# A fused layernorm, attention and LoRA layer: the LoRA adapter selection moved from behind the QKV projection to behind its third weight slab

## The edit

The loads of `a_all` and `bsl` are issued behind the load of slab 2 and not behind that of slab 47. The mask matmul runs behind the matmuls of slab 2, and ScalarE copies its result before its first eviction. VectorE's code is the same, its first wait now counts this earlier copy. The matmuls into `xa_ps` stay where they were, behind slab 47. All other edits adapt the semaphore counts to this order: `p2tm(ft)` is the count of TensorE behind slab `ft`.

```diff
@@ -335,24 +335,28 @@
             xnT_guard.__exit__(None, None, None)
             xaT_guard.__exit__(None, None, None)
             return nc
+        def p2tm(ft):
+            return p2_ten0 + ft + 1 + (1 if ft >= 3 else 0)
+
         @block.gpsimd
         def _(g):
             for ft in range(NQKV):
                 if ft >= 2:
-                    g.wait_ge(TEN.h, p2_ten0 + ft - 1)
+                    g.wait_ge(TEN.h, p2tm(ft - 2))
                 g.dma_start(out=wsl[ft % 2][:].rearrange("p (c f) -> p c f", f=P),
                             in_=wall[ft].rearrange("(c p) f -> p c f", p=P))\
                     .then_inc(WQ[ft % 2].h, 16)
                 WQ[ft % 2].n += 16
-            g.wait_ge(SCA.h, p1_trev_mark[NT - 1])
-            if taps:
-                g.wait_ge(SQ.h, tap_lnst_sq)
-            g.dma_start(out=a_all[:].rearrange("p (c a r) -> p c a r", c=CH, a=3),
-                        in_=ah_d.rearrange("c p a r -> p c a r")).then_inc(GQ.h, 16)
-            GQ.n += 16
-            for a in range(3):
-                g.dma_start(out=bsl[a][:], in_=bh_d[a]).then_inc(BS.h, 16)
-            BS.n += 3 * 16
+                if ft == 2:
+                    g.wait_ge(SCA.h, p1_trev_mark[NT - 1])
+                    if taps:
+                        g.wait_ge(SQ.h, tap_lnst_sq)
+                    g.dma_start(out=a_all[:].rearrange("p (c a r) -> p c a r", c=CH, a=3),
+                                in_=ah_d.rearrange("c p a r -> p c a r")).then_inc(GQ.h, 16)
+                    GQ.n += 16
+                    for a in range(3):
+                        g.dma_start(out=bsl[a][:], in_=bh_d[a]).then_inc(BS.h, 16)
+                    BS.n += 3 * 16
 
         with nc.sbuf_tensor("qsks", [P, TPC * 16], BF16, side="right") as qsks:
             with nc.psum_tensor("qk_ps0", [P, 512], F32) as qk_ps0, \
@@ -374,16 +378,16 @@
                             first, last = (r == 0), (r == 3)
                             bank = 2 * (j % 2)
                             if first and j >= 2:
-                                t.wait_ge(SCA.h, p2_sca0 + 2 * (j - 1))
+                                t.wait_ge(SCA.h, p2_sca0 + 1 + 2 * (j - 1))
                         else:
                             first = last = True
                             bank = 2 * (ft % 2)
                             if ft == 32:
-                                t.wait_ge(SCA.h, p2_sca0 + 14)
+                                t.wait_ge(SCA.h, p2_sca0 + 15)
                             elif ft == 33:
-                                t.wait_ge(SCA.h, p2_sca0 + 16)
+                                t.wait_ge(SCA.h, p2_sca0 + 17)
                             else:
-                                t.wait_ge(SCA.h, p2_sca0 + 16 + 2 * (ft - 33))
+                                t.wait_ge(SCA.h, p2_sca0 + 17 + 2 * (ft - 33))
                         for c in range(CH):
                             for half in range(2):
                                 mm = t.matmul(
@@ -393,10 +397,11 @@
                                     start=(first and c == 0), stop=(last and c == CH - 1))
                         mm.then_inc(TEN.h, 1)
                         TEN.n += 1
-                    t.wait_ge(VEC.h, p0b_mask_mark)
-                    t.matmul(ps_h[:], ones_r[:], h3b[:], start=True, stop=True)\
-                        .then_inc(TEN.h, 1)
-                    TEN.n += 1
+                        if ft == 2:
+                            t.wait_ge(VEC.h, p0b_mask_mark)
+                            t.matmul(ps_h[:], ones_r[:], h3b[:], start=True, stop=True)\
+                                .then_inc(TEN.h, 1)
+                            TEN.n += 1
                     t.wait_ge(VEC.h, p0_vec)
                     for c in range(CH):
                         for half in range(2):
@@ -407,15 +412,18 @@
                     mm.then_inc(TEN.h, 1)
                     TEN.n += 1
                 p2_ten_end = TEN.n
-                p0_ten = p2_ten0 + NQKV + 1
+                p0_ten = p2_ten0 + 4
                 assert p2_ten_end == p2_ten0 + NQKV + 2
 
                 @block.scalar
                 def _(s):
                     qv = qsks[:].rearrange("p (t cc) -> p t cc", cc=16)
                     vv = vall[:].rearrange("p (t cc) -> p t cc", cc=9)
+                    s.wait_ge(TEN.h, p0_ten)
+                    s.activation(hbc[:], ps_h[:], AF.Copy).then_inc(SCA.h, 1)
+                    SCA.n += 1
                     for j in range(NJ):
-                        s.wait_ge(TEN.h, p2_ten0 + 4 * j + 4)
+                        s.wait_ge(TEN.h, p2tm(4 * j + 3))
                         if j == 0:
                             s.wait_ge(VEC.h, p0b_mask_mark)
                         bank = 2 * (j % 2)
@@ -426,7 +434,7 @@
                                 .then_inc(SCA.h, 1)
                             SCA.n += 1
                     for ft in range(32, NQKV):
-                        s.wait_ge(TEN.h, p2_ten0 + ft + 1)
+                        s.wait_ge(TEN.h, p2tm(ft))
                         kv = ft - 32
                         j = kv % 8
                         bank = 2 * (ft % 2)
@@ -440,17 +448,13 @@
                             s.activation(dst, qk_ps[bank + half][:], AF.Identity,
                                          bias=bias).then_inc(SCA.h, 1)
                             SCA.n += 1
-                    s.wait_ge(TEN.h, p0_ten)
-                    s.activation(hbc[:], ps_h[:], AF.Copy).then_inc(SCA.h, 1)
-                    SCA.n += 1
-                    p0_sca = SCA.n
                     s.wait_ge(TEN.h, p2_ten_end)
                     for half in range(2):
                         s.activation(xaT[:, half * 512:(half + 1) * 512],
                                      xa_ps[half][:], AF.Copy).then_inc(SCA.h, 1)
                         SCA.n += 1
                 p2_sca_end = SCA.n
-                p0_sca = p2_sca0 + 49
+                p0_sca = p2_sca0 + 1
                 assert p2_sca_end == p2_sca0 + 51
 
                 @block.vector
@@ -548,9 +552,9 @@
                 for hh in range(32):
                     ft = NQKV + hh
                     if hh == 0:
-                        g.wait_ge(TEN.h, p2_ten0 + 47)
+                        g.wait_ge(TEN.h, p2tm(46))
                     elif hh == 1:
-                        g.wait_ge(TEN.h, p2_ten0 + 48)
+                        g.wait_ge(TEN.h, p2tm(47))
                     else:
                         g.wait_ge(TEN.h, p4_ten0 + hh - 1)
                     g.dma_start(out=wsl[ft % 2][:].rearrange("p (c f) -> p c f", f=P),
```

## The computation

```python
xn = _layernorm(x, axis=-1)                      # x: (2, 4096, 4096) f32
q = einsum('bse,edh->bsdh', xn, Wq) + bq         # 32 heads of 128
k = einsum('bse,edh->bsdh', xn, Wk) + bk         # 8 heads, repeated 4 times
v = einsum('bse,edh->bsdh', xn, Wv) + bv
scores = einsum('bsdh,bseh->bsde', q, k) / sqrt(128)
attn = softmax(scores, axis=-1)                  # (d, e) within one token
a = einsum('bsde,bseh->bsdh', attn, v)
y = einsum('bsd,od->bso', xn, weight) + bias
A, Bw = lora_A[adapter_idx], lora_B[adapter_idx] # one of 3 adapters, or none
lo = einsum('bsr,bor->bso', einsum('bsd,brd->bsr', xn, A), Bw)
return x + a.reshape(x.shape) + y + where(use_lora, lo, 0)
```

## The kernel as it stood

| what | value |
|---|---|
| timed runs, median (lowest to highest) | 1690.86 us (1689.55 to 1693.64) |
| profiled execution, its own time / span of its slowest core | 1684.93 us / 1683.3 us |
| spans of the 8 cores | 1677.3 to 1683.3 us |
| TensorE matmul busy | 1389.2 us (83%) |
| ScalarE / VectorE / GpSimd busy | 497.8 / 261.8 / 185.5 us |
| L389, QKV matmuls, x3072 | 666.4 us busy, 380 ns each |
| L462, wait of VectorE ended by `hbc` | 671.2 us |
| DMA of one `wsl` slab, issue to landing, median | 11.9 us |
| DMA of `a_all` (384 KB) / `bsl` (128 KB, three) | 17.7 / 15.4 us |

### Its profile

How to read it: one execution, slowest core, us unless ns; L and a number is a source line. 1 busy time by engine, 2 the same in 40 slices (tenths; PEclk the granted TensorE clock), 3 DMA queues, 4 the chain that set the end, 5 groups by cost and what they waited for, 6 DMA issues and landing times.

```text
span 1683.3 us, 20147 instructions; the slowest of 8 cores (1677.3 to 1683.3 us)
## 1 busy us (share of the span) xinstructions
PE 1389.2 (83%) x8705; PEld 690.1 (41%) x8705; DVE 261.8 (16%) x236; ACT 497.8 (30%) x496; POOL 185.5 (11%) x111
## 2 busy tenths in 40 slices
PE   1226999999999999999559999999999958656551
PEld 0113444444444444444234444444444446544440
DVE  6894000000000000000200000000000016433432
ACT  2553101110111033333242333333333356444440
POOL 1000111111111111111000111111110110111110
PEclk9999999999999999999769999999999955555555
DMA  9520888888788888778745777777777864899999
GB/s 217 156 79 1 76 76 77 77 77 78 75 80 78 80 78 77 76 75 79 66 100 51 75 70 72 69 70 72 74 76 75 98 86 54 106 114 124 116 122 140
DMA packets 503958, 144.76 MB, mean 86 GB/s; under 512 B 498672, under 2 KB 498704, under 8 KB 502800
## 3 DMA queue, kind: packets, MB, share of 16 engines
q0 software_dynamic: 337856, 101.53, 59.3%
q1 hardware_dynamic: 166016, 41.95, 15.1%
HBM read 207.20 MB, written 20.97 MB: 136 GB/s over the span
## 4 chain that ended last, share of the span: by engine, by line
PE 71%; DVE 8%; DMA 6%; SPq 6%; ACT 4%; issue 2%; ACTq 0%; DVEq 0%; POOLq 0%
PE qk_ps L389 38%; PE f_ps L573 27%; SPq L672 4%; PE s_ps L724 3%; DMA kst<-qkscr 3%; SPq L683 2%; ACT ebf L763 2%; DVE lnst L190 2%; DVE lnst L185 2%; DVE sqscr L186 2%; DMA wsl<-wall 2%; PE a_ps L741 1%; DMA qkscr<-tsb 1%; PE f_ps L578 1%; PE xa_ps L403 1%
## 5 line engine op out<-in xcount | busy, mean ns | idle before, releaser
L389 PE MATMUL qk_ps<-xnT,wsl 128*128 128x512 bf16 x3072 | 666.4, 380 | 1.9 <-ACT xnT L234 0.9
L389 PEld LDWEIGHTS qk_ps<-xnT,wsl 128*128 128x128 bf16 x3072 | 300.8, 98 | 367.3 <-issue 7.9
L573 PE MATMUL f_ps<-xnT,wsl 128*128 128x512 bf16 x2048 | 449.8, 380 | 1.1 <-ACT tsb L513 1.1
L573 PEld LDWEIGHTS f_ps<-xnT,wsl 128*128 128x128 bf16 x2048 | 198.3, 98 | 250.3 <-issue 17.6
L605 ACT ACTIVATE ffno<-f_ps,fb_sb 128x512 f16<-128x512 f32 x64 | 152.4, 2629 | 299.1 <-PE f_ps L578 299.0
L724 PE MATMUL s_ps<-qst,kst 8*128 8x128 bf16 x1024 | 136.0, 299 | 108.0 <-DMA kst<-qkscr 66.5
L763 ACT ACTIVATE ebf<-s_ps 128x512 bf16<-128x512 f32 x256 | 139.8, 595 | 148.3 <-PE s_ps L724 148.0
L343 POOL DMA_DIRECT2D wsl<-wall x48 | 80.5, 1678 | 702.7 <-PE qk_ps L389 690.0
L724 PEld LDWEIGHTS s_ps<-qst,kst 8*128 8x128 bf16 x1024 | 90.7, 125 | 146.4 <-issue 133.5
L424 ACT ACTIVATE qsks<-qk_ps,bqss 128x512 bf16<-128x512 f32 x16 | 36.8, 2535 | 354.2 <-PE qk_ps L389 354.2
L251 PE MATMUL tr_ps<-id_sb,xn 128*128 128x128 bf16 x256 | 33.8, 302 | 112.4 <-ACT xn L226 103.2
(11 more groups left out here) (65 smaller groups left out, 423.2 us busy)
## 6 DMA issues: line engine op xcount, KB each, us to landing
wsl<-wall POOLq DMA_DIRECT2D x80, 1024.0 KB, 11.9
xt<-x_in SPq DMA_DIRECT2D x8, 2048.0 KB, 10.7
xasm<-x_in POOLq DMA_DIRECT2D x10, 1024.0 KB, 13.3
out<-xasm SPq DMA_DIRECT2D x10, 1024.0 KB, 17.6
xasm_e<-x_in POOLq DMA_DIRECT2D x6, 1024.0 KB, 13.8
out<-xasm_e SPq DMA_DIRECT2D x6, 1024.0 KB, 17.2
qkscr<-tsb SPq DMA_DIRECT2D x16, 256.0 KB, 2.6
qst<-qkscr SPq DMA_DIRECT2D x32, 64.0 KB
```

Of the source, the lines that this page charges most:

```text
L389: mm = t.matmul(qk_ps[bank + half][:], wsl[ft % 2][:, c * P:(c + 1) * P], xnT[:, c * TPC + half * 512: c * TPC + (half + 1) * 512], start= ...
L573: t.matmul(f_ps[bank + half][:], wsl[ft % 2][:, c * P:(c + 1) * P], xnT[:, c * TPC + half * 512: c * TPC + (half + 1) * 512], start=(c == ...
```

## A guess before measuring

TensorE was taken as the limit, the weight stream keeping up with little to spare. The gain was 17.5 + 1.5 + 0.5 - 1.5 = 18.0 us, giving 1672.9 us, range 1667 to 1680 us.

## Measured

Change in run time: -0.88%.

The changed kernel took 1676.98 us in the median of 10 runs (1672.18 to 1758.28), beside 1690.97 us of the kernel before: the ratio is 0.9912, with a 95% interval of 0.9901 to 0.9924. It is faster by 14.0 us by the medians and by 14.9 us by the ratio (12.8 to 16.7). In this series and in some of the later ones a few executions ran some per cent longer on one half of the chip; the ratios leave them out, the medians do not. The eight cores do not wait for each other, and the slowest of them sets the time.

The account below looks back on a forecast made before the run.

Parts of the forecast that it names:

- The main cause: Behind slab 47: mask copy and adapter sums leave the path, so TensorE's idle time goes, 17.5 us less.
- The clock term: Matmuls into the selected adapter behind slab 47: slow after the idle time as the granted clock fell; another 1.5 us goes.
- the wait at slab 47: TensorE's wait of 0.52 us at slab 47, beside the adapter loads in flight, goes too; 0.5 us in the sum.
- the price of the adapter loads at the start: Adapter loads share the queue with slabs 2 and 3: at most 2.6 us per slab, 1.5 us taken for both.
- The rival that I named: VectorE's 12 us of sums delay seven slab loads, 2.6 us or more each: about 1691 us; chances 0.04 same, 0.02 slower.

## Review

### Why the prediction was right in its direction and range, and some 3 to 4 us off in its size

The forecast was 1672.9 us, in a range of 1667 to 1680, a gain of 18.0 us; measured were 1676.98 us, against 1690.97 before. By the ratio that is a gain of 14.9 us (12.8 to 16.7). A second series of the changed kernel gave 18.3 us (13.5 to 23.0), so the shortfall is clear of noise in the first series only; what follows rests on the waits in the traces of both.

**The main cause held.** Before the change, TensorE idled 17.5 us behind slab 47, on every core, while ScalarE finished two evictions and copied the mask, and VectorE summed the adapters (12 us). In the changed kernel that idle time is gone, on every core, since the sums are done at 193 to 206 us on the slowest core, beside matmuls that do not need them. With the loads alone moved and the rest left at the end, the gap of 17.5 us and the old time stayed (1690.82 us beside 1690.68). So the outcome is the copy and the sums off the path, not the earlier loads: with the loads left at the end and only the mask and its copy moved, a gap of 3.5 to 6.5 us was left of the 17.5 and the kernel took 1677.04 us, within the intervals all of the gain.

**The clock term held.** I took 1.5 us for matmuls that had run slow behind the idle time. The 64 matmuls into the selected adapter took 15.45 us before (core 3) and 13.93 after (core 1), 1.52 us less, and the granted clock was 1.00 in that stretch. On the eight cores they took 15.36 to 16.81 us before and 13.92 or 13.93 after, so the term was at the low end of what came back. With the loads put last, a gap of 3.5 to 6.5 us remained and they took 15.27 to 16.75 us. The Trainium skill, "TensorE: Matmul & The Clock Gate" (Part 1: The HAM clock gate), says that a clock gate lowers TensorE's rate by how busy it has lately been; the trace agrees in that the granted clock fell to 0.61 in the mean of the idle stretch of before:

```profile
814.00:818.00 4.00, 0.60 (x4) 0.09 (x1) 0.00 (x0) 3.41 (x2) 1.69 (x1) 1.00 0.03 3
818.00:822.00 4.00, 0.00 (x0) 0.00 (x0) 2.26 (x4) 1.32 (x2) 0.00 (x0) 0.50 1.05 93
814.00:832.00 18.00, 0.60 (x4) 0.09 (x1) 11.98 (x6) 4.73 (x3) 1.69 (x1) 0.61 0.62 59
```

These are stretches of the kernel before, core 3 (stretch, length, matmuls, weight loads, VectorE, ScalarE, GpSimd, then the granted clock): from 818 us on the clock was at 0.50. The 0.5 us that I took for the wait at slab 47 went too: in the changed kernel the slowest core waited for slabs 2 and 3 alone.

**The step that failed is the price of the adapter loads at the start.** I bounded the delay of a slab at 2.6 us, from the worst landing (14.7 us) less the median (12.1) on one core, and took 1.5 us for both slabs. What was measured is a wait for slabs 2 and 3 of 6.3 us on core 3 and 6.0 us on core 1, the slowest core, and behind it a stretch at the lower clock (2880 matmuls took 623.04 and 624.03 us on cores 1 and 3, 621.76 us on core 2, which did not wait). In a second execution the longest wait was 5.9 us. What that cost in time is known only roughly. With the same loads issued at 147 us into an empty queue the kernel took 1670.25 us (ratio 0.9888), with them behind slab 24 it took 1666.63 us (ratio 0.9872). Against the changed kernel's first ratio, 0.9912, and times 1690 us, the differences are 4.1 and 6.8 us; against its second, 0.9892, they are 0.7 and 3.4 us. The ratio of the version with slab 24 is a gain of 21.6 us (18.4 to 24.9), and the sum of my gains without the price was 19.5.

**What the wait is made of** is the queue. Slab 2, the adapter loads and slab 3 are issued by GpSimd into one queue, and slab 3 is wanted when slabs 1 and 2 have been multiplied. On core 2 that was 27.3 us after slab 2's issue (161.74 to 189.05); the three loads took 27.1 us (to 188.9) and just fitted; on core 1 they took 33.2 us (163.98 to 197.1). Already before the change the three loads around slab 47 took 28.5 us on core 3 (786.90 to 815.4), here in GpSimd's timeline, with the landing of the second row from the view of tile `wsl` at 800.4 to 801.2 us:

```profile
786.90 1.69 POOL L343 DMA_DIRECT2D wsl<-wall  x1 [12.28 <-PE qk_ps L389]
...
800.71 1.73 POOL L556 DMA_DIRECT2D wsl<-wall  x1 [8.95 <-PE qk_ps L389]
...
DMA to landing us min/median/max: 14.7/14.7/14.7
```

But there slab 48 was not wanted until stage 4, so nothing waited, and its landing of 14.7 us, which I took for the worst of the stream, was a row without a consumer. This sum would not have given the 6 us either: 28.5 less 27.3 is 1.2 us, near the 1.5 that I took. The 33.2 us at the start stand in no row of the kernel before, where the three loads around slab 47 took 26.5 to 28.5 us on the eight cores.

**The rival that I named did not come about.** I feared that VectorE's sums, now beside GpSimd's loads, hold back several slabs. Slab 4 was issued 1.1 us before the sums began, and landed in 9.7 to 12.4 us on all cores. With the sums held back until slab 8, slab 3 was still late on one core (20.8 us, a wait of 7.4 us), and the time was the same as that of the changed kernel on the same chip (ratios 0.9895 and 0.9892). The load of `a_all` itself, on cores 1 and 3, landed after 23.4 and 24.2 us, before VectorE had begun. From slab 4 on the stream of weights kept its pace.

**What stays open** is why the three loads take 27 us in one core and 33 in another. In three profiled executions of kernels with the loads behind slab 2 and the mask behind it, eight landings of slab 3 were over 16 us, and never on both cores of a pair (0 and 1, 2 and 3, and so on). The mask matmul and its copy are not the reason: in all eight cases `a_all` had landed late too (20.8 to 25.3 us after its issue, elsewhere 15.0 to 20.4), and before the mask matmul ran. In all eight it was the core of the pair that had issued slab 2 later by its own count, by 0.1 to 2.4 us. Such a difference stood in the stream before the change as well: in each pair the core with the later count had a median landing of 11.7 to 12.1 us, the other one of 10.0 or 10.1. The Trainium skill, "Trainium Architecture — The Big Picture" (The hierarchy (trn2)), says that the two cores of such a pair share one stack of HBM. The pattern agrees; no run here had one core of a pair load alone, and whether the second to begin is the one that loses cannot be read, as each core's times count from its own start. With the loads alone moved no core of the one profile waited over 1.7 us, and the ratio of 1.0014 has an interval from 0.9989 to 1.0040, so the stall seems to come in some executions and not in others. Over all executions of that kernel the slowest core ended 7.4 us behind the mean of the eight, where it was 6.0 before on the same chip and 7.2 to 8.2 in the kernels that showed the stall. Part of it hides: with the sums held back, the core that had waited 7.4 us ended only 1.0 us behind the next one, having waited 57.7 us for its q and k loads in the last stage where the seven others waited 61.5 to 66.5.

### What to carry to other kernels

When a load is put into a stream that is asked for just in time, add up all loads in its queue from the last issue on time to the next consumer, at the pace of the slowest core, and compare that sum with the work which covers it. Where the two are within a few per cent, as the 28.5 and 27.3 us here, look at all cores and at more than one execution, since one slower core sets the time. Take the landing time from a place where someone waits for the load. The operands of a small side computation can be fetched while the queue is empty or in the middle of the stream; here both left waits of 2 us at most, where the start left 6. And most of a gap behind a stage can go away by moving the first short step of its chain alone.

### What the runs showed of the hardware that was not expected

- The 384 KB of `a_all` and three times 128 KB of `bsl` are 0.75 of a slab's bytes as written, but on core 2 `a_all` landed 8.2 us after slab 2 (172.1 to 180.3 us), and slab 3 landed 8.6 us after that (188.9).
- Behind an idle time of 5.7 us the clock was at its lower level: 7 matmuls in 2.96 us (0.42 us each, where 64 take 13.93, 0.22 each), at a granted 0.57 in the mean of 196 to 200 us. On cores 0, 4, 5 and 7, which had waited 0.3 to 2.3 us for slab 3, the matmuls of slabs 3 to 47 took 621.76 us, as on core 2, which had not waited.

```profile
197.28 2.96 PE L393 MATMUL qk_ps<-xnT,wsl 128*128 128x512 bf16 x7 [5.71 <-DMA wsl<-wall]
```

- VectorE's first sum took 0.66 us on core 1 where it began while GpSimd was issuing a slab load, and 0.35 us where GpSimd was idle. Its timeline in the changed kernel:

```profile
193.28 0.66 DVE L466 TENSOR_SCALAR aselt<-a_all,hbc 128x512 bf16<-128x512 bf16 x1 [45.29 <-ACT hbc L423]
```

GpSimd's issue ran from 192.17 to 193.86 us, and the sum ended at 193.94. The Trainium skill, "SBUF — State Buffer" (SBUF: two separate sides), says that VectorE in some modes and GpSimd hold their common port exclusively, whoever starts first. This row agrees in that VectorE was the one held up, by 0.3 us; it was not held up until the end of the issue as recorded, for then its 0.35 us of work would have ended at 194.2.
